# One block for the second sequence's attention and the first one's feed-forward stage

**Profiler page.** The page is one execution under the profiler, slowest core; times in us unless marked ns, Lnnn a source line. Parts: engine busy times, 40 slices in busy tenths (PEclk is TensorE's granted clock), DMA queues, the critical chain, the costliest instruction groups (busy, mean ns, idle before and its releaser), DMA issues. The chain is left out here.

```text
span 2792.1 us, 38561 instructions; the slowest of 8 cores (2766.6 to 2792.1 us)
## 1 busy us (share of the span) xinstructions
PE 2423.6 (87%) x11618; PEld 934.4 (33%) x11618; DVE 1834.7 (66%) x2605; ACT 1811.3 (65%) x1814; POOL 609.1 (22%) x555
## 2 busy tenths in 40 slices
PE   5999999999676989999829999999996777999986
PEld 2422222222133434444414222222222343444432
DVE  4666777777576968787537455555544868787773
ACT  1388898888655945545111999999995667556431
POOL 1100002333354012233611000000001610223344
PEclk9999999999897999999969999999999989999998
DMA  7644343544344201211265100000002431122112
GB/s 159 128 116 119 117 136 115 154 145 159 124 152 166 69 31 69 83 64 42 76 150 108 26 16 12 16 16 16 16 16 75 152 130 53 53 68 68 61 61 75
DMA packets 76582, 238.33 MB, mean 85 GB/s; under 512 B 8032, under 2 KB 16352, under 8 KB 76128
## 3 DMA queue, kind: packets, MB, share of 16 engines
q0 software_dynamic: 41696, 126.36, 15.7%
q1 hardware_dynamic: 34688, 109.51, 12.1%
HBM read 210.94 MB, written 42.21 MB: 91 GB/s over the span
## 5 line engine op out<-in xcount | busy, mean ns | idle before, releaser
L632 ACT ACTIVATE s_pt<-s_sc,s_bnd 128x1024 bf16<-128x1024 f32 x1024 | 1097.0, 1119 | 166.4 <-PE s_sc L386 139.6
L401 PE MATMUL s_avp<-s_pt,s_vsb 128*65 128x512 bf16 (+1 forms) x2048 | 629.7, 385 | 37.4 <-DVE s_ivfm L530 32.6
L955 PE MATMUL s_hp<-s_xqfm,s_w1g 128*128 128x512 bf16 x2048 | 470.2, 385 | 18.1 <-DVE s_sgb L1106 10.8
L990 PE MATMUL s_fps<-s_w2q,s_gact 128*128 128x512 fp8e4 x2048 | 462.1, 386 | 20.5 <-POOL s_gact L1229 11.4
L386 PE MATMUL s_sc<-s_qk 64*128 64x512 bf16 x2048 | 403.4, 390 | 28.5 <-ACT s_pt L632 22.3
L1189 ACT ACTIVATE s_gact<-s_hb,cb_sb,cw_sb 128x512 bf16<-128x512 bf16 x256 | 187.5, 803 | 303.7 <-DVE s_hb L1050 303.7
L345 PE MATMUL s_qkp<-s_xn,s_xqfm 128*128 128x512 bf16 x1024 | 380.6, 393 | 4.4 <-DVE s_bnd L475 4.3
L1229 POOL CAST s_gact<-s_yi 128x1024 bf16<-128x1024 int16 x128 | 181.7, 1446 | 678.8 <-DVE s_yi L1114 678.8
L990 PEld LDWEIGHTS s_fps<-s_w2q,s_gact 128*128 128x128 bf16 x2048 | 203.1, 99 | 271.4 <-issue 39.7
L955 PEld LDWEIGHTS s_hp<-s_xqfm,s_w1g 128*128 128x128 fp8e4 x2048 | 197.4, 99 | 251.6 <-issue 32.2
L401 PEld LDWEIGHTS s_avp<-s_pt,s_vsb 128*65 128x65 bf16 (+1 forms) x2048 | 211.8, 110 | 202.3 <-issue 104.0
(11 more groups left out here) (118 smaller groups left out, 2458.7 us busy)
## 6 DMA issues: line engine op xcount, KB each, us to landing
s_wst<-w_t POOLq DMA_DIRECT2D x64, 1024.0 KB, 6.7
s_w1g<-w1q SPq DMA_DIRECT2D x64, 512.0 KB, 3.3
s_wst<-x SPq DMA_DIRECT2D x32, 512.0 KB, 4.2
s_ivfm<-sums SPq DMA_DIRECT2D x128, 128.0 KB, 3.0
s_xb<-x SPq DMA_DIRECT2D x32, 512.0 KB, 3.8
x2scr<-s_xb SPq DMA_DIRECT2D x32, 512.0 KB, 2.6
s_x2b<-x2scr POOLq DMA_DIRECT2D x16, 1024.0 KB, 5.3
out<-s_x2b POOLq DMA_DIRECT2D x32, 512.0 KB, 3.8
```

Of the source, the lines that this page charges most:

```text
L401: t_.matmul(acc[0:rows, h * 512:(h + 1) * 512], vsb[:, v0:v1], exps(t)[:, h * 512:(h + 1) * 512], start=(kt == 0), stop=(kt == NT - 1)).th ...
L632: a.activation(exps(t), scp[t % 2][:], AF.Exp, bias=small(p, 13)).then_inc(ex)
L955: ins = t.matmul(hps[h][:, (c - 2 * h) * 512:(c - 2 * h + 1) * 512], w1g[:, w0:w0 + 128], xqfm[:, x0:x0 + 512], start=(dc == 0), stop=(dc ...
L990: ins = t.matmul(fps[:, f0:f0 + 512], gact[:, g0:g0 + 128], w2q[:, c * D + nb * 512:c * D + (nb + 1) * 512], start=(c == 0), stop=(c == HC ...
```

**Old kernel.**

| what | us |
|---|---|
| median of 3 runs (2788.49 to 2795.48) | 2793.83 |
| profiled execution, its own time | 2793.98 |
| its span, slowest of 8 cores (2766.6 to 2792.1) | 2792.1 |
| TensorE busy | 2423.6 (87%) |
| VectorE busy | 1834.7 (66%) |
| ScalarE busy | 1811.3 (65%) |
| of it 1,024 exponentials of 1,119 ns (L632) | 1097.0 |
| GpSimd busy | 609.1 (22%) |

**Computes.**

```python
x = L0_attn_x                                   # (16, 2048, 1024)
x = x + layernorm(attention(layernorm(x)))      # 16 heads of 64, then @ wo.T + bo
x = x + layernorm(ffn(layernorm(x)))
def ffn(x):
    h = bit_linear(x, w1)                       # act_quant(x) @ weight_quant(w1).T, 4096 wide
    h = silu(depthwise_conv1d(h, conv_w, conv_b))
    return bit_linear(h, w2)
```

**Change tried.** Buffers get fixed places (`AT`), the three PSUM tensors are shared by all stages, and the semaphores of the attention stage are the sequence's own. The attention stage becomes a set of functions, one per engine. For the first sequence they fill a block of their own; for the second they run on each engine behind its feed-forward work of the first sequence, in the same block. Weights (`early_loads`), x and the norm of the first four tiles of the second sequence are put among the last slices. The norm's small columns now have four places, not two. The shared semaphores are cleared by GpSimd at the end of that block.

```diff
-    for s in range(SEQS):
-        if s:
-            _zero_semaphores(ctx)
-        _seq(ctx, s)
+    front = [Attention(ctx, s, xqfm[s], wo[s], attn[s], ivfm[s]) for s in range(SEQS)]
+    with nc.Block() as blk:
+        front[0].alone(blk)
+    _p4_proj_ln(ctx, 0, attn[0], wo[0], xqfm[0], ivfm[0], w1g[0])
+    _p5_ffn(ctx, 0, xqfm[0], ivfm[0], w1g[0], front[1])
+    _p4_proj_ln(ctx, 1, attn[1], wo[1], xqfm[1], ivfm[1], w1g[1])
+    _p5_ffn(ctx, 1, xqfm[1], ivfm[1], w1g[1], None)
...
+    EARLY = 4 if s else 0
...
+    acc, qkp, scb = ctx.ps
+    scp = (scb[:, 0:1024], scb[:, 1024:2048])
...
     def lncol(i, c, n=1):
-            return st[:, (i % 2) * 20 + c:(i % 2) * 20 + c + n]
+        return st[:, (i % 4) * 20 + c:(i % 4) * 20 + c + n]
...
     def sync(sp):
+        if s:
+            sp.wait_ge(slices, 24)
         for i in range(NT):
             load_x(i)
         for b in range(32):
             move_sums(b)
...
+    def early_loads(g):
+        if s:
+            g.wait_ge(h_done, 64)
+            g.wait_ge(prod, 32)
+            g.wait_ge(side, 32)
+            g.wait_ge(edge, 32)
+            g.wait_ge(summed, 64)
+            g.wait_ge(max_tr, 4)
         g.dma_start(wv..., dr["wv_t"]...).then_inc(wv_in, 16)
         load_qk(g, 0, 256, wqk_a)
+        g.memset(one16[:], 1.0).then_inc(ones_m)
...
     def gpsimd(g, out_stored=None):
+        if s:
+            g.wait_ge(slices, 32)
         g.memset(bass.AP(vsb, 64, [[VW, 128], [129, NT * NPAIR]]), 1.0).then_inc(ones_m)
+        powers(g, EARLY, NT)
         load_qk(g, 256, D, wqk_b)
+        if s:
+            g.wait_ge(out_stored, 256)
         g.dma_start(wo...).then_inc(wo_in, 16)
...
         def values(tt):
             t_.wait_ge(cp, tt + 1)
             if tt >= 2:
                 t_.wait_ge(v_out, tt - 1)
+            elif s:
+                t_.wait_ge(f_copied, 8)
...
     def stats(v, i):
         v.wait_ge(x_in[i % 4], 16 * (i // 4 + 1))
-        if i >= 2:
-            v.wait_ge(xnd, i - 1)
-            v.wait_ge(off, i - 1)
+        if i >= 4:
+            v.wait_ge(xnd, i - 3)
+            v.wait_ge(off, i - 3)
...
         for i in range(-2, NT + 5):
-            if i + 2 < NT:
+            if EARLY <= i + 2 < NT:
                 stats(v, i + 2)
             if 1 <= i <= NT:
                 x_copy(i - 1)
-            if i + 2 < NT:
+            if EARLY <= i + 2 < NT:
                 offset(v, i + 2)
             if 3 <= i < NT + 3:
                 v_evac(i - 3)
...
 def _p5_ffn(...):
         def grp(P):
-            o = (P // 8 % 2) * HC * 512 + (P % 8) * 2048
+            o = ((P // 8 + 1) % 2) * HC * 512 + (P % 8) * 2048
...
         def _(sp):      # and likewise tensor, vector, scalar: behind their own loop
+            if after:
+                after.sync(sp)
...
         def _(v):       # in the loop over P, at its end
+                if after and P == NP + 6:
+                    for i in range(after.early):
+                        after.stats(v, i)
+                if after and P == NP + 8:
+                    for i in range(after.early):
+                        after.offset(v, i)
...
         def _(a):
+                if after and P == NP + 9:
+                    after.normed(a, 0, after.early)
...
         def _(g):
+                if after and P == NP + 4:
+                    after.early_loads(g)
+                if after and P == NP + 7:
+                    after.powers(g, 0, after.early)
-            g.wait_ge(out_st, 32 * NQ)
+            if after:
+                after.gpsimd(g, out_st)
+                for sem_ in ctx.sems.values():
+                    g.sem_clear(sem_)
+            else:
+                g.wait_ge(out_st, 32 * NQ)
```

More of the change, by code:

```diff
@@ L44, in __init__, with place @@
         self.sems = {}
+        self.base = 0
+    def place(self, s, name, shape, dtype):
+        return self.nc.alloc_sbuf_tensor_at(f"s{s}_{name}", shape, dtype, offset=self.base + AT[name])
     def sem(self, name):
@@ L80, in build_nc @@
         sb[n] = nc.alloc_sbuf_tensor(n + "_sb", shp, dt)
+    ctx.base = (nc.sbuf_base + 31) // 32 * 32
+    ctx.ps = [nc.alloc_psum_tensor(n, [128, c], F32) for n, c in (("psa", 1024), ("psb", 1024), ("psc", 2048))]
     _p0(ctx)
-    for s in range(SEQS):
-        if s:
-            _zero_semaphores(ctx)
-        _seq(ctx, s)
-    return nc
[L90 to L95, removed]
+    xqfm = [ctx.place(s, "xqfm", [128, DC * S], BF16) for s in range(SEQS)]
+    ivfm = [ctx.place(s, "ivfm", [128, S], F32) for s in range(SEQS)]
+    attn = [ctx.place(s, "attn", [128, DC * S], BF16) for s in range(SEQS)]
+    wo = [ctx.place(s, "wo", [128, DC * D], BF16) for s in range(SEQS)]
+    w1g = [ctx.place(s, "w1g", [128, 2 * 4096], F8) for s in range(SEQS)]
+    front = [Attention(ctx, s, xqfm[s], wo[s], attn[s], ivfm[s]) for s in range(SEQS)]
[5 more added lines that the diff above has]
+    _p5_ffn(ctx, 1, xqfm[1], ivfm[1], w1g[1], None)
+    return nc
 def _p0(ctx):
@@ L117, in _, with _attention @@
             g.wait_ge(bias, 32)
[L120 to L138, removed]
+def _attention(ctx, s, wt, wo, attn, ivr, parts):
     nc, dr, sb = ctx.nc, ctx.dr, ctx.sb
     def sem(name):
-        return ctx.sem(f"p3_{name}")
+        return nc.alloc_semaphore(f"s{s}p3_{name}")
     wqk_a, wqk_b, wv_in, wo_in = [nc.alloc_semaphore(f"s{s}p3_{n}_in")
@@ new lines, in xtp, with lncol, qbuf, kbuf @@
+    def xtp(i):
+        return acc[:, (i % 2) * 512:(i % 2) * 512 + 512].bitcast(BF16)
+    def lncol(i, c, n=1):
+        return st[:, (i % 4) * 20 + c:(i % 4) * 20 + c + n]
+    def qbuf(p):
+        return qk[:, (p % 2) * 2 * S:(p % 2) * 2 * S + S]
+    def kbuf(p):
+        return qk[:, (p % 2) * 2 * S + S:(p % 2) * 2 * S + 2 * S]
+    def bank(n):
+        return qkp[:, (n % 2) * 512:(n % 2) * 512 + 512]
+    def square(n):
+        return sq[:, (n % 2) * 512:(n % 2) * 512 + 512]
+    def small(p, c, n=1):
+        return bnd[:, (p % 2) * 16 + c:(p % 2) * 16 + c + n]
@@ new lines, in exps, with raw, final, sync @@
+    def exps(t):
+        return pt[:, (t % 4) * 1024:(t % 4) * 1024 + 1024]
+    def raw(k):
+        return wst[:, (k % 2) * U:(k % 2) * U + U]
+    def final(u):
+        return wf8[:, (u % 2) * U:(u % 2) * U + U]
+    def sync(sp):
+        def load_x(i):
+            if i == 4:
+                sp.wait_ge(wv_in, 16)
+            if i >= 4:
+                sp.wait_ge(xnd, i - 3)
+            sp.dma_start(xbuf(i), dr["x"][s, i * 128:(i + 1) * 128, :]
+                         ).then_inc(x_in[i % 4], 16)
+        def move_sums(b):
+            sp.wait_ge(taken, 2 * b + 2)
+            for h in range(2):
+                sp.dma_start(dr["sums"][b % 2, h:h + 1, :],
+                             ivr[64 - h:65 - h, h * 512:(h + 1) * 512]).then_inc(parked, 16)
+            sp.wait_ge(parked, 32 * b + 32)
+            if b >= 1:
+                sp.wait_ge(nrm, 3 * b)
+            for h in range(2):
+                sp.dma_start(ivr[64 * h:64 * h + 64, 1024:1536],
+                             bass.AP(dr["sums"], (b % 2 * 2 + h) * 512, [[0, 64], [1, 512]])
+                             ).then_inc(moved, 16)
+        if s:
+            sp.wait_ge(slices, 24)
+        for i in range(NT):
+            load_x(i)
+        for b in range(32):
+            move_sums(b)
@@ new lines, in load_qk, with powers @@
+    def load_qk(g, c0, c1, done):
+        for i, name in enumerate(("wq_t", "wk_t")):
+            g.dma_start(
+                wt[:].rearrange("p (g dc he) -> p g dc he", g=2, dc=DC)[:, i, :, c0:c1],
+                dr[name][:, c0:c1].rearrange("(dc p) he -> p dc he", p=128)
+                ).then_inc(done, 16)
+    def powers(g, i0, i1):
+        for i in range(i0, i1):
+            g.wait_ge(stat, 4 * i + 4)
+            if i >= 4:
+                g.wait_ge(xnd, i - 3)
+            g.tensor_tensor(lncol(i, 15), lncol(i, 14), sb["nhalf"][:, 0:1],
+                            ALU.pow).then_inc(pw)
@@ new lines, in gpsimd, with load_w, store_f8, bound_root @@
+    def gpsimd(g, out_stored=None):
+        def load_w(k):
+            if k < 2:
+                g.wait_ge(xnd, NT)
+            elif k < 34:
+                g.wait_ge(w_sum, k - 1)
+            else:
+                g.wait_ge(w_int, 2 * (k - 34) + 2)
+            u = k % 32
+            if u < 16:
+                src = dr["w1_t"][(u % 2) * 512:(u % 2) * 512 + 512,
+                                 (u // 2) * 512:(u // 2) * 512 + 512].rearrange(
+                                     "(dc p) c -> p dc c", p=128)
+                dst = raw(k).rearrange("p (dc c) -> p dc c", dc=4)
+            else:
+                src = dr["w2_t"][(u - 16) * 256:(u - 15) * 256, :].rearrange(
+                    "(c p) d -> p c d", p=128)
+                dst = raw(k).rearrange("p (c d) -> p c d", c=2)
+            g.dma_start(dst, src).then_inc(w_raw[k % 2], 16)
+        def store_f8(u):
+            g.wait_ge(w_int, 2 * u + 2)
+            if u >= 2:
```

(342 more changed lines are left out.)

456 lines of the change are left out of this document (87 added, 369 removed).

**Effect.** The edit saved 1.6% of the run time.

The kernel after takes 2749.2 us (median of its undisturbed runs, 2746.87 to 2750.56; executions in which one die ran at a lower granted clock are left out). Its time over that of before is 0.9843 with a 95% interval of 0.982 to 0.9867: 0.0157 of some 2793 us is 44 us, with 37 to 50 us in the interval. The profiled execution took 2750.56 us.

What follows compares the result with a forecast made beforehand. Around the change TensorE was taken as bound by feed-forward products, then nothing of its own, until the engines pace it from the first value evacuation. Sum: 2793.8 - 42 + 4, about 2756 us, range 2746 to 2768.

Steps and rivals of the forecast that it cites:

- the seam is a wait, which can be hidden: Between last feed-forward product and first value evacuation: loads, statistics, norm move earlier; evacuation ends 1420 against 1461.8, gaining 42 us.
- wv as what holds the first values: Between the sequences before the change: wv lands 22.3 us after issue, and the first value product starts at 1448.79.
- VectorE's last statistics and GpSimd's last stores would stay in the seam: After the last product: statistics until 1406.6, values near 1408; fifth tile's root held until 1412.69 + 1.14, evacuation ends 1420.
- the weights would hold up stores, x2 (the residual) and a cast, and cost some 4 us: Last slices, GpSimd's queue: stores behind 3 MB land near 1378, next cast 0 to 7 us late, taken as 4.
- the first sequence's stages would keep their times: First sequence's own stages: times should stay as before, adding nothing to the sum.
- new places would not slow the exponentials: Strongest way to slower: new layout costs 1,024 exponentials 4.5% more, 51 us, giving 2807 us; chance of slower 0.03.

**Why the prediction was right.**

The forecast was 2756 us within 2746 to 2768; the kernel takes 2749.2 us, 0.9843 of before. **The main cause is the seam between the two sequences**, from TensorE's last feed-forward product to the first evacuated value tile of the second sequence: 60.9 us (median of the cores) before, 19.5 us after, so 41.3 of the 44 us measured. In it had stood, one behind the other, the last statistics and stores, the end of the block with the clearing of semaphores, the landing of the weights of the values and that of a fifth x tile.

- *That the seam is a wait, which can be hidden* held. With one block alone, and the loads behind the last slice, the seam was 47.5 us and the kernel about 17 us faster; with loads and norm early and the blocks kept apart, 35.5 us and about 33 us; with both, 19.5 us and 44 us. The single gains of 13.4 and 25.4 us make some 39 of the 41.3 us: the waits stood one behind the other, so either part shortens the chain and neither is enough alone. The forecast named wv as what holds the first values; it did not name that the fifth x tile was asked for only when wv had landed and held the evacuation after it. Early weights remove both, so the sum did not suffer.
- *That VectorE's last statistics and GpSimd's last stores would stay in the seam* held. The first values start 8.6 us behind the last product (forecast 8.4), the first evacuation ends 19.5 us behind it (forecast 20.4). That four tiles are normed ahead of these stores is worth 12.0 us: with the loads early but the norm behind, the seam was 31.6 us and the kernel about 38 us faster than before, not 44.
- *That the weights would hold up stores, x2 (the residual) and a cast, and cost some 4 us* was right in its mechanism and too large. GpSimd waited 10.98 us for its stores where it had waited 1.85 us, and issued x2 at 1376.75 us (forecast 1378). But the cast ended at 1379.49, and TensorE wanted it at 1373.30 + 27.79 / 4 = 1380.25 us: 0.76 us to spare. After the change the 27.79 us of the last four slices' products grew on one core only, by 0.17 us; in the variants with early loads the cast came up to 1.41 us late. The term measured 0 to 1.4 us instead of 4, because wv (the weights of the values) landed in 14.1 to 16.4 us and wk (of the keys) in 17.8 to 20.5 us after issue, where the forecast took 22.3 and 29.7 us from the seam before; so the size of this term is what the forecast had wrong. That the landing of the weights sets the delay is shown core by core: over this kernel and the two variants with early loads TensorE lost at most 0.2 us where wk landed within 20.5 us, and waited 0.55 us where it took 21.0, and 0.80 to 1.41 us where it took 21.2 to 21.8.
- *Why the weights landed sooner* is shown in part. In the seam before, the first four x tiles were asked for in the same microseconds as the weights and four more when wv landed; after the change four had been asked for 11 us earlier and the next ones after wk had landed. In the kernel with the loads behind the last slice the first four were also some 14 us ahead, the next ones again went out when wv landed, and wv took 16.8 to 19.4 us and wk 26.4 to 28.2 us. So x tiles beside wk go with its slow landing; how much of wv's gain is theirs stays open, as two output stores stood just ahead of wv in that kernel. The Trainium skill (DMA: Bandwidth & Descriptors, Queues, rings and completion order) says that a DMA engine goes round between the queues that have work and takes a packet from one queue's ring at a time. The trace agrees: in the seam before, the fifth x tile, asked for on SyncE's queue 20 us behind wk, had landed by 1454.78 us, some 3 us ahead of wk on GpSimd's queue, while after the change the stores behind 3 MB on GpSimd's own queue landed 13.6 us after issue, where the median store took 3.8 us.
- *That the first sequence's stages would keep their times, and that new places would not slow the exponentials*, held: the last product of the first sequence ended at 1392.6 us before and 1393.4 us after (median of the cores), an exponential takes 1,118 ns, and with the fixed places, the shared PSUM tensors and the four norm columns alone the kernel took 0.9984 of before (0.9965 to 1.0003).
- *Open*: the forecast's sum was 38 us and the runs gained 44. Of the 6 us between, 4 are the term above; the seam gave 0.7 us less than forecast, and some 3 us are not in the seam. Outside it the profiled executions took 2720.3 us before and 2719.3 us after (mean of the cores), and in the four variants 2717.0 to 2725.0 us, so 3 us lie within what executions differ by, and the interval of 37 to 50 us holds 41.3 too. The variants gained 2 to 9 us more than their seams by their ratios. Against the mean of all 13 counted runs of the kernel before in the session of the variants, 2797.5 us, that is 2 to 5 us: the kernel with the blocks apart is then 29 us faster, not 33, and the one with the norm behind 34, not 38. The kernel with places alone also shows some 4.5 us, with zero inside its interval, and 2.4 us of it are in its seam. If the new places give a few microseconds, these runs can't tell.

**What to carry to other kernels.**

Between two independent passes, measure from the last product of one to the first full-rate tile of the next, and list the waits in that stretch in order; here hidden loads and norms gave 25 of the 41 us of seam while an end of block stood behind them, a joint block gave 13 while the loads started at its seam, and only both gave all. Look also for a load that waits for another load, as the fifth x tile did for wv: moving the first moves both. Give the work that moves forward a place in each engine's program ahead of the old pass's last chain (statistics, residual, stores), or it waits for that chain in order. Small stores issued behind a big load on the same queue landed only behind it here (13.6 us instead of 3.8): look at who waits for the small ones and how much slack it has.

**What the runs showed of the hardware.**

- The end of a block with its stores, the clearing and the next start is dear: with loads and norm early and the blocks kept apart, TensorE stood 24.64 us with its next operands in place, of it 10.19 us in which GpSimd had only its last stores to await, semaphores to clear and a block to enter.
- In the kernel after, TensorE paused for 6.94 us between the transposes of the second and the third tile (1401.98 to 1408.92 us). From 1409 to 1413 us the granted clock is 0.50, the lower of its two levels, and from 1413 on it is 1.00 again; the first values took 5.23 us for 16 products, partly at the lower level, where later ones take 3.62. The first weight loads of that group stand 0.43 us apart. The Trainium skill (TensorE: Matmul & The Clock Gate, Wait — 56ns, not 53.3ns?) gives 426.7 ns from start to start for such a product at 1.2 GHz, and the trace agrees.
- In the kernel after, where nothing in the seam waits for a transfer, it is the same on all cores to 0.1 us; before, where wv's landing and a fifth x tile stood in it, it differed by 6.9 us between cores. With the loads early and the norm behind it still differed by 0.6 us.
